# A decoder layer in split fp32: small bias columns moved in SBUF, whole-array low scores, and another order of VectorE's list

## What was changed

The 4-float columns `bq_col` and `bk_col` become views of one tensor of 32 floats (128 bytes) behind `attn`, and `b1_col` (16 floats, 64 bytes) goes to the end of the feed-forward part's tensors. `kb_lo` gets the shape and the blocks of `kb_hi`, so that the low scores become matmuls of 128 rows. VectorE makes the low parts of the value blocks and the mask behind the low queries and low columns, and TensorE waits for key blocks and value blocks apart.

```diff
+LINE = 32
-            bq_col = sb("bq_col", [P, EC])
             bout_row = sb("bout_row", [P, E])
             causal = sb("causal", [P, P])
-            kb_hi, kb_lo = sb("kb_hi", [P, PAIRS, P], fp32r), sb("kb_lo", [P, EC, P], fp32r)
+            kb_hi, kb_lo = pair("kb", [P, PAIRS, P])
             vb = pair("vb", [P, PAIRS, P])
-            bk_col = sb("bk_col", [P, EC])
             qo = pair("qo", [P, EC, TILE])
             attn = pair("attn", [P, 4, TILE])
+            bias_cols = sb("bias_cols", [P, LINE])
+            bq_col, bk_col = bias_cols[:, 0:EC], bias_cols[:, EC:2 * EC]
...
-                    own, other = (kb_hi[cols(at_rows, HEAD_DIM), :, :].rearrange("p (m o) n -> p m o n", o=2)
-                                  [:, :, h // 2, cols(h % 2, KEYS)] for at_rows in (h, (h + 2) % HEADS_PER_CHUNK))
-                    BLOCKS.append(((own, kb_lo[r, :, cols(h % 2, KEYS)]), keys_now[r, :, :]))
+                    own, other, low = (
+                        part_[cols(at_rows, HEAD_DIM), :, :].rearrange("p (m o) n -> p m o n", o=2)
+                        [:, :, h // 2, cols(h % 2, KEYS)]
+                        for part_, at_rows in ((kb_hi, h), (kb_hi, (h + 2) % HEADS_PER_CHUNK), (kb_lo, h)))
+                    BLOCKS.append(((own, low), keys_now[r, :, :]))
...
                             for i in range(NB):
                                 dve.bn_aggr(mv[:, i, :], stats1[:, i, :]).then_inc(ln[1], 1)
-                            dve.wait_ge(mask_loaded, 32 * (b + 1))
-                            dve.tensor_scalar(mask_f[:, :], mask_i[:, :], 0.0, None, ALU.not_equal
-                                              ).then_inc(mask_ready, 1)
                             for rows in (first(b), not first(b)):
                                 if rows:
                                     dve.wait_ge(z2T_done, NB * (b + 1))
                                     norm_rows(dve, lambda i: x_in[:, i, :], mv, rstd, ln, t)
                                 else:
-                                    dve.wait_ge(kv_hi, len(SECOND + BLOCKS) * (b + 1))
-                                    for (hi, lo), source in BLOCKS:
+                                    dve.wait_ge(kv_hi, len(SECOND + BLOCKS) * b + len(SECOND) + HEADS_PER_CHUNK)
+                                    for (hi, lo), source in BLOCKS[:HEADS_PER_CHUNK]:
                                         dve.tensor_tensor(lo, source, f(hi), ALU.subtract).then_inc(kv_ready, 1)
+
+                        def mask_and_values(b):
+                            dve.wait_ge(mask_loaded, 32 * (b + 1))
+                            dve.tensor_scalar(mask_f[:, :], mask_i[:, :], 0.0, None, ALU.not_equal
+                                              ).then_inc(mask_ready, 1)
+                            dve.wait_ge(kv_hi, len(SECOND + BLOCKS) * (b + 1))
+                            for (hi, lo), source in BLOCKS[HEADS_PER_CHUNK:]:
+                                dve.tensor_tensor(lo, source, f(hi), ALU.subtract).then_inc(kv_ready, 1)
...
                                 for c in range(EC):
                                     chunk_low(dve, a, c, 4)
+                                mask_and_values(b)
                                 dve.wait_ge(mask_ready, b + 1)
...
                         def cross_scores(m, banks=SCORE_BANK):
-                            for n, r in enumerate(HALVES):
-                                pe.matmul(bank[banks[2 * m + n]][:, :], kb_lo[r, m, :], qo[n][r, m, :],
+                            for n in range(2):
+                                j = 2 * m + n
+                                pe.matmul(bank[banks[j]][:, :], kb_lo[:, j, :], qo[n][:, m, :],
                                           start=True, stop=False)
-                            for n in range(2):
-                                pe.matmul(bank[banks[2 * m + n]][:, :], kb_hi[:, 2 * m + n, :], qo[n][:, m, :],
+                                pe.matmul(bank[banks[j]][:, :], kb_hi[:, j, :], qo[n][:, m, :],
                                           start=False, stop=True).then_inc(s2_done, 1)
...
-                                pe.wait_ge(kv_ready, len(BLOCKS) * (b + 1))
+                                pe.wait_ge(kv_ready, len(BLOCKS) * b + HEADS_PER_CHUNK)
                                 for m in range(2):
                                     pe.wait_ge(q_lo, 2 * (EC * b + 2 * m + 2))
                                     cross_scores(m)
...
                             if b is not None:
+                                pe.wait_ge(kv_ready, len(BLOCKS) * (b + 1))
                                 cross_output(b, 0)
...
             w2p = pair("w2p", [P, FC, E])
-            b1_col = sb("b1_col", [P, FC])
             b2_row = sb("b2_row", [P, E])
             hid = pair("hid", [P, 4, TILE])
             gelu_out = sb("gelu_out", [P, 2, TILE])
             z3_cols = sb("z3_cols", [P, EC, TILE])
+            b1_col = sb("b1_col", [P, FC])
```

More of the change, by code:

```diff
@@ L392, in _ @@
                         for _ in range(WARM_UP):
-                            pe.matmul(bank[7][:, :], kb_lo[:, 0, :], kb_lo[:, :, :].rearrange("p c n -> p (c n)"),
+                            pe.matmul(bank[7][:, :], kb_lo[:, 0, :], kb_lo[:, 0:EC, :].rearrange("p c n -> p (c n)"),
                                       start=True, stop=True)
```

## The program it belongs to

```python
x = x + self_attn(layernorm(x))            # blocks of 128 rows, causal, one head of 512
# cross-attention: 16 heads of 32, 64 keys of a context, silu in place of softmax
q, k, v = heads(layernorm(x) @ Wq.T + bq), heads(ctx @ Wk.T + bk), heads(ctx @ Wv.T + bv)
scores = where(mask == 0, -1e9, einsum('bhqd,bhkd->bhqk', q, k) * 32 ** -0.5)
x = x + einsum('bhqk,bhkd->bhqd', silu(scores), v).reshape(B, Sq, 512) @ Wo.T
x = x + gelu(layernorm(x) @ w1 + b1) @ w2 + b2      # 512 -> 2048 -> 512
```

## Baseline

| | |
|---|---|
| time, median of 3 (lowest, highest) | 1301.24 us (1297.89, 1301.48) |
| profiled execution, its own time | 1300.65 us |
| its span | 1298.4 us |
| TensorE (PE) busy | 1275.7 us, 98%, 5785 matmuls |
| VectorE (DVE) busy | 667.0 us, 51% |
| ScalarE (ACT) busy | 488.2 us, 38% |
| GpSimd (POOL) busy | 244.5 us, 19% |
| `L49`/`L50`/`L51` of the feed-forward down products | 512 each, mean 396, 396, 395 ns |
| the same with `w_parts` and `qo` / `attn` and `vb` / `probT` and `yv` | 128 / 64 / 32 each |
| `L846`, half-array low scores | 64, mean 500 and 503 ns |
| `L849`, whole-array high scores | 64, mean 509 and 404 ns |
| granted TensorE clock, mean | 0.997 of full speed |

### Its profile

One profiled execution on the slowest core, in us unless ns is written; L12 is line 12 of the kernel. 1 busy time (PEld: TensorE's weight loads), 2 busy tenths in 40 slices (PEclk: granted clock), 3 DMA queues, 4 the chain that ended last, 5 costly groups with the idle time before them and its releaser, 6 DMA issues.

```text
span 1298.4 us, 15599 instructions
## 1 busy us (share of the span) xinstructions
PE 1275.7 (98%) x5785; PEld 1034.4 (80%) x5785; DVE 667.0 (51%) x1210; ACT 488.2 (38%) x887; POOL 244.5 (19%) x225
## 2 busy tenths in 40 slices
PE   9989999999999999989999999999999999999998
PEld 7877878787878787767888888888888888888887
DVE  7475767676768685855742433333424334433211
ACT  7245555555554545444332222222222222222221
POOL 2303232323232323238700102001001011020000
PEclk9999999999999999999999999999999999999999
DMA  8220202020202020306210010010010100100000
GB/s 291 74 73 1 86 1 85 1 86 0 85 0 85 0 85 0 121 1 223 94 65 1 1 65 1 1 65 0 15 49 0 65 0 0 65 0 0 33 1 33
DMA packets 40486, 60.04 MB, mean 46 GB/s; under 512 B 4224, under 2 KB 14464, under 8 KB 40448
## 3 DMA queue, kind: packets, MB, share of 16 engines
q1 hardware_dynamic: 40448, 59.53, 13.8%
HBM read 41.17 MB, written 18.35 MB: 46 GB/s over the span
## 4 chain that ended last, share of the span: by engine, by line
PE 54%; DMA 1%; SPq 0%; DVE 0%; ACT 0%; issue 0%; DVEq 0%
PE bank L50 18%; PE bank L51 18%; PE bank L49 18%; DMA w_raw<-in_w 0%; DMA x_dram<-resid 0%; DVE resid L1156 0%; SPq L1039 0%; DVE w_parts L184 0%; ACT w_parts L180 0%; SPq L1037 0%; SPq L188 0%; SPq L1036 0%; DVEq L1155 0%; SPq L1046 0%
## 5 line engine op out<-in xcount | busy, mean ns | idle before, releaser
L1146 DVE TENSOR_TENSOR hid_lo<-gelu_out,hid_hi 128x512 fp32r<-128x512 f32 x128 | 98.4, 769 | 410.3 <-ACT gelu_out L1113 410.3
L49 PE MATMUL bank<-zT,w_parts 128*128 128x512 f32 x768 | 300.9, 392 | 5.4 <-DVE zT L149 1.8
L51 PE MATMUL bank<-zT,w_parts 128*128 128x512 f32 x768 | 301.0, 392 | 0.0
L50 PE MATMUL bank<-zT,w_parts 128*128 128x512 f32 x768 | 301.0, 392 | 0.0
L1109 ACT ACTIVATE hid_hi<-bank,b_col 128x512 fp32r<-128x512 f32 x128 | 88.1, 688 | 503.9 <-PE bank L51 503.8
L49 PE MATMUL bank<-w2p_hi,hid_lo 128*128 128x512 f32 x512 | 202.6, 396 | 0.4 <-DVE hid_lo L1146 0.4
L50 PE MATMUL bank<-w2p_lo,hid_hi 128*128 128x512 f32 x512 | 202.5, 396 | 0.0
L51 PE MATMUL bank<-w2p_hi,hid_hi 128*128 128x512 f32 x512 | 202.4, 395 | 0.0
L49 PEld LDWEIGHTS bank<-zT,w_parts 128*128 128x128 f32 x768 | 144.8, 189 | 39.2 <-issue 3.0
L50 PEld LDWEIGHTS bank<-zT,w_parts 128*128 128x128 f32 x768 | 144.9, 189 | 32.1
L51 PEld LDWEIGHTS bank<-zT,w_parts 128*128 128x128 f32 x768 | 144.8, 189 | 31.0
(11 more groups left out here) (141 smaller groups left out, 1823.4 us busy)
## 6 DMA issues: line engine op xcount, KB each, us to landing
x_in<-in_x SPq DMA_DIRECT2D x32, 256.0 KB, 3.3
x_dram<-resid SPq DMA_DIRECT2D x32, 256.0 KB, 2.1
w_raw<-in_w SPq DMA_DIRECT2D x32, 256.0 KB, 3.7
resid<-x_dram SPq DMA_DIRECT2D x32, 256.0 KB, 3.3
out_dram<-resid SPq DMA_DIRECT2D x32, 256.0 KB, 2.1
resid<-in_wqkvT SPq DMA_DIRECT2D x12, 256.0 KB, 4.6
mask_i<-in_mask SPq DMA_DIRECT2D x16, 128.0 KB, 2.7
values_now<-values_dram SPq DMA_DIRECT2D x8, 256.0 KB, 2.7
```

Source lines behind the costliest of these rows:

```text
L49: pe.matmul(out_ap, lhs[1], rhs[0], start=start, stop=False)
L50: pe.matmul(out_ap, lhs[0], rhs[1], start=False, stop=False)
L51: return pe.matmul(out_ap, lhs[0], rhs[0], start=False, stop=stop)
L1146: dve.tensor_tensor(hid[1][:, c % 4, :], gelu_out[:, c % 2, :], f(hid[0][:, c % 4, :]), ALU.subtract).then_inc(hid_lo, 1)
```

## Forecast, written ahead of the run

TensorE was taken to bound both halves of the kernel, busy 1275.7 of 1298.4 us. Terms 10 + 4.5 + 6 + 6 = 26.5 us off 1301.2 gave 1274.5 us, range 1265 to 1289.

## Measured

Faster: a run takes 2.3% less time than it did.

The changed kernel took 1270.23 us (median of 4, 1269.33 to 1270.46) against 1299.99 us before (median of 4, 1297.89 to 1301.48). The ratio is 0.9771, 95% interval 0.9754 to 0.9788: faster by 29.8 us. The profiled execution took 1269.33 us with a span of 1266.9 us.

What follows compares the result with a forecast made beforehand.

Steps and rivals of the forecast that it cites:

- where the operands of TensorE start in SBUF: Matmuls with operands behind the small columns stand wider apart; moving them gains about 10 us feed-forward, 4.5 us attention.
- Whole-array low scores: Cross-attention scores: eight score matmuls take 2.20 us, whole-array ones in an unbroken row 1.82 us; about 6 us in all.
- the multiplication of one group's saving by all 32 groups: Cross-attention scores: the saving read from one stretch was applied over 32 groups of four, about 6 us.
- VectorE's list: Value blocks and mask moved behind the low queries, for which TensorE waits 9.2 us in total, let go of about 6 us.
- The way to a slower kernel: Whole-array low products cost two full spacings, delayed masks hold up the third value product's bank: about 1307 us; slower 0.03.

## Afterwards

### Why the prediction was right, and where its terms were off

The forecast was 1274.5 us (its terms add up to 1274.7), the kernel took 1270.23 us; the range of 1265 to 1289 us holds it. The direction and the largest cause were right by their mechanism. That the total is off by only 4.3 us is in part luck: one term was about 3 us too low, one 2 us too high and one 4 us too low. Measured one after another the three parts give 17.5, 3.8 and 10.3 us by the medians, 31.6 us; the profiled spans give 16.3, 3.8 and 11.4 us, and fell by 31.5 us (1298.4 to 1266.9); the two medians of the result lie 29.8 us apart.

**The main cause was where the operands of TensorE start in SBUF, as forecast.** With nothing changed but the place of three small bias columns, the kernel took 1284.33 us against 1301.88 us, 17.5 us less and over half of the whole gain. The step said that products whose operands lie behind the columns stand 0.234 us apart and the others 0.227 us, and that this difference goes: the 1536 down products of the feed-forward part (`hid` stationary, `w2p` moving) went from 0.234 to 0.227 us.

**That term was forecast as 14.5 us and measured 17.5.** What it left out are the up products (`w1_parts` stationary, `zT` moving). They looked unharmed, as the forecast read their distance in a stretch with no down products between. Behind each down block, though, their first six distances were 0.232 us in the mean, and now they are 0.227: 0.03 us a block, about 3 us over 111 such blocks. The feed-forward part lost 13.1 us in all, of which 10 were forecast. In the attention part the term was a little too high: 4.5 us were forecast, and with the columns alone moved the feed-forward part starts 3.5 us earlier.

**What about the place matters is more than a multiple of 128 bytes.** With `hid` (the stationary operand) moved by 128 bytes the kernel took 1282.96 us, as much as with 64 bytes (1282.91). With the moving operand `w2p` moved along by 128 bytes it took 1271.93 us, with `hid` moved by 256 bytes 1270.24 us, and with both moved by 64 bytes 1275.72 us. So of the starts that were run, the fast ones have both operands at the same remainder modulo 256 bytes; the whole gain came at remainders 128 and 0, and at 192 somewhat over half of it. That the changed kernel meets this was not foreseen and is due to its sizes: its block of 128 bytes for the columns stands behind every tensor whose partner lies ahead of it, and `yv` and `probT` behind it agree with each other. Only `yv` and `zT`, in the self-attention scores, disagree after the change as before, and their pairs of matmuls did not come closer (0.225 us a pair before, 0.227 after). The Trainium skill, page "TensorE: Matmul & The Clock Gate", section "Step-by-step: what each phase is for", says that TensorE reads the streaming operand and the weights over two separate SBUF ports and that loading the next weights takes no read bandwidth from the running matmul. The runs here don't bear that out as far as time goes: the same matmuls stand 3% further apart when only the relation of the two starts changes, and the measurement decides. By which mechanism the two reads meet is not shown by any run.

**Whole-array low scores were forecast as 6 us and gave about 3.8 by themselves.** Put on top of the moved columns, with VectorE's old list, they took the kernel from 1284.33 to 1280.55 us (3.6 us in the traces). The step that failed is the multiplication of one group's saving by all 32 groups. It was read from the last two of a tile's four groups of score matmuls, where nothing is waited for. There it holds: 2.40 us for the two became 2.04, 2.5 us over seven tiles. In a tile's first two groups the wait for the low queries took the saving back: from the transposes to the last score it was 4.26 us with half-array and 4.29 us with whole-array scores. The remaining 1 us lies in the first tile, where one wait was shorter and the granted clock was 1.00 over 20 us instead of 0.91; it is not the matmuls' own. The mechanism itself held. Two half-array matmuls started 0.01 us apart, but the whole-array one behind them came only 0.43 us later, against 0.23 us a matmul in the new order. The Trainium skill, page "TensorE: Matmul & The Clock Gate", section "The mechanism", says that a weight load overlaps with matmuls in flight only when its row group is another one; by that rule the whole-array load has to wait for both halves. The trace agrees for the load behind the half-array pair, with its 0.43 us, but not for one whole-array matmul behind another: these start 0.23 us apart, and a load of 0.19 us runs beside a matmul of 0.39 us. The measurement decides, so the rule by itself doesn't explain the 0.43 us, and why the pair holds up what follows stays open.

**VectorE's list was forecast as 6 us and gave 10.3.** The new list makes the value blocks and the mask behind the low queries that TensorE waits for, instead of ahead of them. With the old list put back into the changed kernel it took 1280.55 us instead of 1270.2. TensorE's waits for the low queries were 9.0 us with the old list and 2.5 us with the new one, 6.5 us where about 6 were forecast. Two terms were left out. Behind the longest of them, 3.0 us, the granted clock was 0.86 over 12 us, which costs another 1.7 us and does not occur in the changed kernel. And a wait costs more than its recorded length, as the row of matmuls breaks: in a tile's first two groups, from the transposes to the last score it went from 4.29 to 3.37 us, 0.92 us of which 0.66 was the wait, so 0.26 us more in each of six tiles, 1.6 us. The three make 9.8 us. The spans differ by 11.4 us; the 1.6 us left stand ahead of the first scores, where the granted clock was 0.86 over 12 us in the one trace and 1.00 in the other. It was 0.86 there in another kernel with the new list too, which took 1270.24 us, so that difference is not the list's. Scores and list together gave 14 us where 12 were forecast, with 6 and 6 for the parts replaced by 4 and 10. The new list was not run with half-array scores, so what it would give without them is not known.

**The way to a slower kernel did not occur.** It had the whole-array low products cost two full distances where the half-array pair cost one, and the later masks hold up the value product. The group got shorter, and no wait for masks shows among TensorE's.

### What to carry to other kernels

Before tuning the order of matmuls that keep TensorE busy all the time, measure the distance between their starts by pair of operands. If equal shapes differ by a few per cent, print the SBUF starts of the stationary and the moving tensor, and make them agree modulo 256 bytes on multiples of 128; here a 64-byte column declared between two large tensors was enough to spoil it and cost 12.7 us. Only 128x512 fp32r matmuls with a weight load each were tried. Whether a saving in TensorE's matmuls reaches the end depends on the wait behind them, so test it together with the change that removes the wait.

### What the runs showed of the hardware that was not expected

- 128x512 fp32r matmuls with a weight load each stand 0.227 us apart when stationary and moving operand start at one remainder modulo 256 bytes on a multiple of 128, 0.231 us when they agree at remainder 192, and 0.233 to 0.234 us when they don't agree (three combinations).
- The slowdown outlasts the badly placed operands: in the kernel before, behind a block of twelve slow products, the first six distances of matmuls with well-placed operands were still 0.232 us in the mean. With `w2p` moved by 64 and `hid` by 128 bytes it was the first three (0.231 us).
- With both `w2p` and `hid` at remainder 0 and the operands of the neighbouring products at 128, the distance at the switch between them and the one behind it took 0.47 us together instead of 0.45, while the others stayed at 0.227 each. That suggests that the weights loaded for the next product and the data streaming for the present one are what must agree; this was not tested by itself.
- After one wait of 3.0 us at the head of the last step, TensorE's granted clock fell from its upper level of 2.4 GHz (0.86 in the mean over 12 us); after waits of up to 1.1 us in the same place it stayed at 1.00. Behind a wait of 1.8 us ahead of the first scores it was 0.86 over 12 us in some traces and 1.00 in others, with the same work around it.
- A wait in the middle of a row of matmuls cost 0.92 us where its recorded length was 0.66 us.
